# Row maxima transposed by TensorE, and the order of one DMA queue, in a causal attention stage

**Profile.** How to read it: one execution, slowest core, us unless ns; L and a number is a source line. 1 busy time by engine, 2 the same in 40 slices (tenths; PEclk the granted TensorE clock), 3 DMA queues, 4 the chain that set the end, 5 groups by cost and what they waited for, 6 DMA issues and landing times. The chain is left out here.

```text
span 1564.9 us, 29799 instructions
## 1 busy us (share of the span) xinstructions
PE 1260.7 (81%) x9076; PEld 902.8 (58%) x9078; DVE 1007.8 (64%) x2707; ACT 818.8 (52%) x1788; POOL 813.9 (52%) x1489
## 2 busy tenths in 40 slices
PE   2898998899898889988988921969988898989850
PEld 1555554455555555555554511868888787888740
DVE  3666666566565656656665538857777676767558
ACT  0355554455454455545544622957666666666540
POOL 1244444445444444545344557048877877777750
PEclk9999999999999999999999965989999999989985
DMA  3223332432333233323324124001111111111219
GB/s 84 93 76 109 96 102 68 116 106 84 86 104 94 68 114 108 94 76 109 102 57 120 35 76 112 0 28 42 42 40 39 42 39 37 36 39 39 40 38 311
DMA packets 153304, 121.24 MB, mean 77 GB/s; under 512 B 84584, under 2 KB 113520, under 8 KB 153200
## 3 DMA queue, kind: packets, MB, share of 16 engines
q1 hardware_dynamic: 141680, 96.86, 21.7%
q0 software_dynamic: 9216, 18.89, 4.4%
q10 hardware_dynamic: 2304, 4.20, 0.7%
HBM read 71.12 MB, written 48.76 MB: 77 GB/s over the span
## 5 line engine op out<-in xcount | busy, mean ns | idle before, releaser
L519 DVE TENSOR_REDUCE neg_max<-sa 128x2 fp32r<-128x1024 f32 (+3 forms) x512 | 411.5, 815 | 320.8 <-PE sa L364 320.4
L460 ACT ACTIVATE probs<-st 128x384 f32<-128x384 f32 (+1 forms) x768 | 403.5, 527 | 405.9 <-PE st L376 400.4
L309 POOL TENSOR_SCALAR_AFFINE_SELECT probs<-probs 128x128 f32<-128x128 f32 (+1 forms) x768 | 249.9, 332 | 377.5 <-ACT probs L460 376.5
L376 PE MATMUL st<-q_stack,k_pad 128*128 128x256 f32 (+2 forms) x1024 | 367.8, 401 | 2.2 <-ACT probs L460 1.7
L361 PE MATMUL sa<-k_pad,q_stack 128*128 128x256 f32 (+2 forms) x1024 | 281.5, 357 | 94.1 <-DMA k_pad<-k_scratch 91.4
L376 PEld LDWEIGHTS st<-q_stack,k_pad 128*128 128x128 f32 x1024 | 177.7, 194 | 150.4 <-ACT probs L460 87.1
L361 PEld LDWEIGHTS sa<-k_pad,q_stack 128*128 128x128 f32 x1024 | 182.4, 200 | 119.4 <-DMA k_pad<-k_scratch 101.4
L389 PE MATMUL pv<-probs,v_aug 128*32 128x512 f32 (+3 forms) x2048 | 205.9, 476 | 0.0
L987 POOL DMA_INDIRECT xg<-xn_scratch,from_row x144 | 155.8, 1082 | 94.1 <-DVE from_row L1130 50.9
L1034 PE MATMUL up<-xt_hi,w_cur 128*128 128x256 f32 x576 | 175.4, 304 | 8.5 <-issue 3.8
L1000 POOL DMA_INDIRECT y_scratch<-z,to_row x144 | 155.7, 1081 | 35.9 <-issue 35.6
(11 more groups left out here) (173 smaller groups left out, 1543.2 us busy)
## 6 DMA issues: line engine op xcount, KB each, us to landing
q_stack<-q_scratch SPq DMA_DIRECT2D x64, 256.0 KB, 2.8
k_pad<-k_scratch SPq DMA_DIRECT2D x256, 64.0 KB, 2.4
q_scratch<-q_hi SPq DMA_DIRECT2D x32, 256.0 KB, 2.9
k_scratch<-k_hi SPq DMA_DIRECT2D x32, 256.0 KB, 3.3
y<-y_scratch SPq DMA_DIRECT2D x16, 512.0 KB, 5.7
q_scratch<-q_lo SPq DMA_DIRECT2D x17, 256.0 KB, 2.9
k_scratch<-k_lo SPq DMA_DIRECT2D x17, 256.0 KB, 3.6
x_row<-L_attn_x SPq DMA_DIRECT2D x16, 256.0 KB, 3.0
```

The source lines that it names most:

```text
L309: pool.affine_select(out=blk, in_=blk, compare_op=ALU.is_ge, fill=0.0, base=0, pattern=[[0, w], [1, P]], channel_multiplier=-1).then_inc(m ...
L376: last = nc.tensor.matmul(st[:, t % 2, at:at + w], k_pad[:, G * g + j, kk * P:(kk + 1) * P], q_stack[:, g, S - w:S], start=True, stop=True)
L460: nc.scalar.activation(probs[:, n % 2, j, lo:lo + w], st[:, k % 2, at:at + w], ACT.Exp).then_inc(exp_done, 1)
L519: V.tensor_reduce(neg_max[:, n % 2, 0:G * NT].rearrange("p (j i) -> p j i", i=NT) [:, 2 * pair:2 * pair + 2, i], sa[:, k % 2, :, 0:(i + 1) ...
```

**Old kernel.**

- time, median of 3: 1582.14 us (1577.86 to 1582.15)
- profiled execution, its own time: 1566.68 us
- its span: 1564.9 us
- PE busy: 1260.7 us (81%)
- PE weight loads busy: 902.8 us (58%)
- DVE busy: 1007.8 us (64%)
- ACT busy: 818.8 us (52%)
- POOL busy: 813.9 us (52%)
- granted TensorE clock, mean: 0.912 of full speed

**Computes.**

```python
x = x + attn(layernorm(x), W_qkv, W_out)
# attn, cut:
qkv = jnp.einsum('bsd,ndh->bnsh', x, W_qkv)
q, k, v = jnp.split(qkv, 3, axis=-1)
attn = jnp.einsum('bnqh,bnkh->bnqk', q, k) * scale
attn = jax.nn.softmax(attn + mask, axis=-1)          # mask: causal, -1e10
out = jnp.einsum('bnqk,bnkh->bnqh', attn, v)
out = out.reshape(B, -1, S)
return jnp.einsum('bds,nhd->bsd', out, W_out)
x = x + experts(layernorm(x), ...)                   # not touched
```

**Modification.** The maxima are kept without padding, transposed by TensorE (mT) into an unused part of the PSUM tile sa, copied out by VectorE (mE), and moved with one store (mW) and one load for the four heads (mR). In the token order the group's loads (SR) stand first in a slot; mT and mE come after B2, mW after PV1 and mR after A5 or B10; in slot 0 AR and XL move behind mW. The six stores of terms become four, two of which write the same source twice by a broadcast.

```diff
@@ -45,7 +45,7 @@
         xn2_d = nc.dram_tensor("xn2_scratch", (BATCHES * S, D), F32).ap()
         q_d = nc.dram_tensor("q_scratch", (NH * HD, C, S), F32).ap()
         k_d = nc.dram_tensor("k_scratch", (NH * HD, C, S), F32).ap()
-        max_d = nc.dram_tensor("max_scratch", (2, P, R), F32).ap()
+        max_d = nc.dram_tensor("max_scratch", (2, G, S), F32).ap()
         att_d = nc.dram_tensor("att_scratch", (2, 2, NH, S // HD, 4 * HD), F32).ap()
 
         ident = sb("ident", [P, P])
@@ -79,8 +79,8 @@
         q_stack = sb("q_stack", [P, NG, S], F32R)
         k_pad = sb("k_pad", [P, NH, S], F32R)
         v_aug = sb("v_aug", [P, 2, NT, NH, R])
-        neg_max = sb("neg_max", [P, 2, R], F32R)
-        neg_maxT = sb("neg_maxT", [P, 2, R])
+        neg_max = sb("neg_max", [P, 2, G, NT], F32R)
+        neg_maxT = sb("neg_maxT", [G * NT, 2, P])
 
         PT_OFF = [0, 512, 1024, 896]
         PT_COLS = 1280
@@ -118,7 +118,7 @@
         max_stored = sem("max_stored")
         max_landed = [sem(f"max_landed{g}") for g in range(NG)]
         sa_written, sa_read = sem("sa_written"), sem("sa_read")
-        maxT_done = sem("maxT_done")
+        maxT_written, maxT_done = sem("maxT_written"), sem("maxT_done")
         st_written, exp_done, masked = sem("st_written"), sem("exp_done"), sem("masked")
         pv_written, pv_read = sem("pv_written"), sem("pv_read")
         rden_done, rscale_done, on_done = sem("rden_done"), sem("rscale_done"), sem("on_done")
@@ -131,12 +131,12 @@
 
 
         SLOT = {
-            0: "mT SR A0 B0 PV0 B1 A1 B2 AR XL A2 B3 PV1 B4 A3 B5 V A4 B6 PV2 B7 A5 B8 PV3 B9 out A6 B10 OT RC A7 B11 ON",
-            1: "mT SR A0 B0 PV0 B1 A1 B2 A2 B3 PV1 B4 A3 B5 A4 B6 PV2 B7 ln2 A5 B8 PV3 B9 rs2 A6 B10 OT RC A7 B11 zn ON",
-            2: "mT SR A0 B0 PV0 B1 A1 B2 zT A2 B3 PV1 B4 A3 B5 ln A4 B6 PV2 B7 LG A5 B8 PV3 B9 rs1 A6 B10 LGa OT RC A7 B11 xn ON",
-            3: "mT SR A0 B0 PV0 B1 A1 B2 xT A2 B3 PV1 B4 A3 B5 Q A4 B6 Ql PV2 B7 A5 B8 K PV3 B9 A6 B10 Kl ST OT RC A7 B11 ON",
+            0: "SR A0 B0 PV0 B1 A1 B2 mT mE A2 B3 PV1 mW AR XL B4 A3 B5 V A4 B6 PV2 B7 A5 B8 PV3 B9 out A6 B10 mR OT RC A7 B11 ON",
+            1: "SR A0 B0 PV0 B1 A1 B2 mT mE A2 B3 PV1 mW B4 A3 B5 A4 B6 PV2 B7 ln2 A5 mR B8 PV3 B9 rs2 A6 B10 OT RC A7 B11 zn ON",
+            2: "SR A0 B0 PV0 B1 A1 B2 zT mT mE A2 B3 PV1 mW B4 A3 B5 ln A4 B6 PV2 B7 LG A5 mR B8 PV3 B9 rs1 A6 B10 LGa OT RC A7 B11 xn ON",
+            3: "SR A0 B0 PV0 B1 A1 B2 xT mT mE A2 B3 PV1 mW B4 A3 B5 Q A4 B6 Ql PV2 B7 A5 mR B8 K PV3 B9 A6 B10 Kl ST OT RC A7 B11 ON",
         }
-        AHEAD = {"SR": 4, "A": 3, "mT": 2, "B": 1, "PV": 0, "OT": 0, "RC": 0, "ON": 0}
+        AHEAD = {"SR": 4, "A": 3, "mT": 2, "mE": 2, "mW": 2, "mR": 2, "B": 1, "PV": 0, "OT": 0, "RC": 0, "ON": 0}
         BATCH_OF = {"ln": 2, "rs1": 2, "xn": 2, "xT": 2, "Q": 2, "Ql": 2, "K": 2, "Kl": 2, "ST": 2, "V": 1, "XL": 0,
                     "AR": -1, "out": -1, "ln2": -1, "rs2": -1, "zn": -1, "zT": -1, "LG": -1, "LGa": -1}
         FIRST = "ln rs1 xn xT Q Ql K Kl ST SR0 SR1 SR2 SR3 V"
@@ -180,15 +180,17 @@
                 if b > 0:
                     for g in range(NG):
                         sp.wait_ge(stacked[g], 16 * (1 + G) * b)
-                for half, (hi, lo, to, terms) in enumerate(((q_hi, q_lo, q_d, (0, 1, 0)), (k_hi, k_lo, k_d, (0, 0, 1)))):
+                for half, (hi, lo, to, hi_rows, lo_row) in enumerate(((q_hi, q_lo, q_d, slice(0, 3, 2), 1),
+                                                                      (k_hi, k_lo, k_d, slice(0, 2), 2))):
                     sp.wait_ge(hi_done, 2 * b + half + 1)
                     sp.wait_ge(lo_done, 2 * b + half + 1)
-                    for c in range(TERMS):
-                        sp.dma_start(to[:, c, :], (hi, lo)[terms[c]][:, :].bitcast(F32)).then_inc(qk_stored, 16)
+                    sp.dma_start(to[:, hi_rows, :], hi[:, :].bitcast(F32).unsqueeze(1).broadcast_to([P, 2, S]))\
+                        .then_inc(qk_stored, 16)
+                    sp.dma_start(to[:, lo_row, :], lo[:, :].bitcast(F32)).then_inc(qk_stored, 16)
 
             def load_group(n):
                 b, g = n // NG, n % NG
-                sp.wait_ge(qk_stored, 16 * 2 * TERMS * (b + 1))
+                sp.wait_ge(qk_stored, 16 * 4 * (b + 1))
                 if b > 0:
                     sp.wait_ge(st_written, NB_ * (n - NG + 1))
                 sp.dma_start(q_stack[:, g, :].bitcast(F32), q_d.rearrange("m c s -> (m c) s")[P * g:P * g + P, :])\
@@ -222,18 +224,16 @@
                 elif kind == "XL":
                     sp.dma_start(x_all[:, n * NT:(n + 1) * NT, :],
                                  x[n, :, :].rearrange("(p t) d -> p t d", t=NT)).then_inc(x_all_loaded[n % 2], 16)
-                elif kind == "mT":
-                    g = n % NG
+                elif kind == "mW":
                     sp.wait_ge(maxT_done, n + 1)
                     if n >= 2:
-                        sp.wait_ge(max_landed[(n - 2) % NG], 16 * G * ((n - 2) // NG + 1))
-                    sp.dma_start(max_d[n % 2, :, :], neg_maxT[:, n % 2, :]).then_inc(max_stored, 16)
+                        sp.wait_ge(max_landed[(n - 2) % NG], 16 * ((n - 2) // NG + 1))
+                    sp.dma_start(max_d[n % 2, :, :].rearrange("j (i q) -> (j i) q", i=NT), neg_maxT[:, n % 2, :])\
+                        .then_inc(max_stored, 16)
+                elif kind == "mR":
                     sp.wait_ge(max_stored, 16 * (n + 1))
-                    by_u = max_d[n % 2, :, :].rearrange("(u m) r -> m u r", m=R)
-                    for j in range(G):
-                        sp.dma_start(q_stack[R * j + MROW:R * j + MROW + 1, g, :].bitcast(F32)
-                                     .rearrange("p (i u r) -> p i u r", i=NT, r=R),
-                                     by_u[NT * j:NT * j + NT, :, :].unsqueeze(0)).then_inc(max_landed[g], 16)
+                    sp.dma_start(q_stack[MROW::R, n % NG, :].bitcast(F32), max_d[n % 2, :, :])\
+                        .then_inc(max_landed[n % NG], 16)
                 elif kind == "ON":
                     b, g = n // NG, n % NG
                     sp.wait_ge(on_done, n + 1)
@@ -369,7 +369,7 @@
 
                 third, j, g = t // G, HEAD_OF[t % G], n % NG
                 if t == 0:
-                    pe.wait_ge(max_landed[g], 16 * G * (n // NG + 1))
+                    pe.wait_ge(max_landed[g], 16 * (n // NG + 1))
                 if n > 0 or t >= 2:
                     pe.wait_ge(exp_done, NB_ * n + t - 1)
                 for kk, at, w in ([(0, 0, 512)], [(1, 0, 384)], [(3, 0, 256), (2, 256, 256)])[third]:
@@ -403,6 +403,11 @@
                     b_step(n, k)
                 elif kind == "PV":
                     pv_part(n, k)
+                elif kind == "mT":
+                    pe.wait_ge(sa_read, NA * (n + 1) + (1 if n + 1 < GROUPS_ALL else 0))
+                    nc.tensor.transpose(sa[0:G * NT, 0, 1, S - P:S],
+                                        neg_max[:, n % 2, :, :].bitcast(F32).rearrange("p j i -> p (j i)"),
+                                        ident[:, :]).then_inc(maxT_written, 1)
                 elif kind == "xT":
                     misc_free("xT", n)
                     pe.wait_ge(ln1_done, n + 1)
@@ -440,7 +445,7 @@
                     nc.scalar.activation(xnT[:, :], misc[:, :], ACT.Copy).then_inc(xT_done, 1)
                 elif kind in ("Q", "K"):
                     if kind == "Q" and n > 0:
-                        act.wait_ge(qk_stored, 16 * 2 * TERMS * n)
+                        act.wait_ge(qk_stored, 16 * 4 * n)
                     act.wait_ge(misc_written, misc_use(kind, n))
                     dst, scale = (q_hi, SCALE) if kind == "Q" else (k_hi, 1.0)
                     nc.scalar.activation(dst[:, :], misc[:, :], ACT.Copy, scale=scale).then_inc(hi_done, 1)
@@ -486,7 +491,6 @@
 
             V.memset(q_lo[:, :].bitcast(F32), 0.0)
             V.memset(k_lo[:, :].bitcast(F32), 1.0)
-            V.memset(neg_max[:, :, :].bitcast(F32), 0.0)
             V.memset(k_pad[:, :, :].bitcast(F32), 0.0)
             V.memset(v_aug[:, :, :, :, :], 0.0).then_inc(v_zero, 1)
             dve.wait_ge(v_zero, 1)
@@ -516,14 +520,15 @@
                 elif kind == "A":
                     i, pair = NT - 1 - k // 2, k % 2
                     dve.wait_ge(sa_written, NA * n + k + 1)
-                    V.tensor_reduce(neg_max[:, n % 2, 0:G * NT].rearrange("p (j i) -> p j i", i=NT)
-                                    [:, 2 * pair:2 * pair + 2, i],
+                    V.tensor_reduce(neg_max[:, n % 2, 2 * pair:2 * pair + 2, i],
                                     sa[:, k % 2, :, 0:(i + 1) * P], AX.X, ALU.max, negate=True).then_inc(sa_read, 1)
-                elif kind == "mT":
-                    dve.wait_ge(sa_read, NA * (n + 1))
+                elif kind == "mE":
+                    dve.wait_ge(maxT_written, n + 1)
+                    if n + 1 < GROUPS_ALL:
```

(3 more changed lines are left out.)

**Outcome.** The edit saved 6.7% of the run time.

| | before | changed |
|---|---|---|
| time, median of 10 executions each | 1581.15 us (1570.89 to 1590.84) | 1475.67 us (1461.86 to 1485.18) |
| ratio | | 0.9327 (95%: 0.9289 to 0.9364) |
| span of the profiled execution | 1564.9 us | 1478.2 us |
| attention stage: start of its last score matmul | 905.8 us | 805.1 us |
| TensorE's waits for k_pad, attention | 91.4 us in 43 | 5.7 us in 1 |

The ratio goes by the executions in the faster of the program's two states, so it is not quite the quotient of the medians (one of the changed kernel's ten, 1485.18 us, was in the slower). The change is faster by 6.7%, and all of that lies in the attention stage: its last score matmul starts 100.7 us earlier (905.8 less 805.1). The part behind it differed the other way in these two executions (659.1 us, then 673.1), so the spans of the two profiles differ by less than the timed runs do.

What follows compares the result with a forecast made beforehand. It took TensorE, busy 0.89 or more, to bound the attention stage. Sum: 1582 - 91 (k_pad waits) - 15 (clock) + 20 (transpositions) + 24 (late maxima) = 1520 us, 8 times in 10 between 1488 and 1558.

Steps and rivals of the forecast that it cites:

- 15 us back from the clock: Attention stage, first matmuls after a wait: they run at the lower clock; some 15 us expected back.
- 20 us for TensorE's transpositions: TensorE, each of 64 groups: an added transposition and weight load, 17 us at 272 ns, near 20 with gaps.
- all 91 us of waits for k_pad go: First score matmul of a group: loads issued about 5.2 us earlier take off all 91 us of waits.
- the way to end slower: Sync queue: load of maxima late in all 64 groups, 3 us each, 192 us against 106 gained, about 1,690 us.
- The waits for the maxima: Loads of maxima, now last in the queue, land late in 16 groups, 1.5 us each: 24 us added.
- The four stores for six: Stores of terms: four in place of six move the same bytes and save little.

**Why the prediction was wrong.**

The forecast was 1520 us (range 1488 to 1558) from 1582; 1475.67 us was measured, from 1581.15. The direction was right. The forecast gain was 62 us and the measured one 105. Two terms of its sum were mis-sized, what the lower clock costs above all, and its largest term was put down to the wrong part of the change.

**The main cause.** The kernel issues its transfers on one sync queue, in rounds, one for each group of four heads. TensorE needs a round's last load, and in 43 of 64 groups it waited for it. Four loads of the row maxima held the queue for 2.59 us a round; one load holds it for about 0.54. With that one edit alone, on the kernel before, the time was 0.9379 of before (0.9332 to 0.9425), against 0.9327 (0.9289 to 0.9364) for the whole change. TensorE's waits for k_pad, the load that it needs for a group's first scores, fell from 91.4 to 30.6 us, and the clock stayed up.

**The first term that was mis-sized: 15 us back from the clock; it was about 37.** The attention stage shortened by 101 us (866 to 765). TensorE's idle time gave 69 of them, its busy time 32. The granted clock was at its lower level for 92.2 us of the stage before and for 10.2 after, and TensorE was busy for 83.7 and for 10.2 of them. The forecast looked at the first matmuls behind a wait alone:

```profile
499.26 1.22 PE L361 MATMUL sa<-k_pad,q_stack 128*128 128x512 f32 x2 [2.11 <-DMA k_pad<-k_scratch]
...
501.18 1.72 PE L389 MATMUL pv<-probs,v_aug 128*32 128x512 f32 x8
```

The first line took 0.73 us where the wait was short. But the clock was still at its lower level in the second line, whose eight matmuls took 1.07 us at 467.41 us of the changed kernel, at full clock. If half of the time at the lower level is lost, that is 42 us before and 5 after, 37 us. This is an estimate, and a run bears it out: the kernel with the one edit of the single load, which asks the same matmuls of TensorE as the kernel before, was busy 67.4 us less at the lower level (83.7 to 16.3) and 36.9 us less in all (773.1 to 736.2). The Trainium skill, "TensorE: Matmul & The Clock Gate", section "HAM oscillation — how this bites in real kernels", describes this pattern: waits for DMA between bursts of matmuls let the clock fall to half, and the next burst starts cold. This trace agrees, with a mean clock of 0.95 against 0.99.

**The second term that was mis-sized: 20 us for TensorE's transpositions; they cost some 5 to 8.** The forecast took a transposition's duration, 272 ns, as its price. The trace shows 280 ns each and 17.9 us in all, but the durations of neighbouring matmuls overlap, and at 459.30 us of the changed kernel the next one starts 0.02 us behind a transposition. With the time at the lower level counted half, TensorE was busy 728, 728, 730 and 731 us in the four kernels measured without the transposition, and 735, 736, 737 and 737 us in the four with it. The difference is about 7 us, 0.1 us for each of 64. That too is an estimate, from one trace of each kernel.

**The argument that failed: the change puts the group's loads ahead of the maxima in the queue, 5.2 us earlier, so all 91 us of waits for k_pad go.** They did go in the changed kernel (91.4 to 5.7 us), so this term came out nearly right. But the order alone does not do it: with nothing but the loads moved to the front, the kernel took 1.0105 of before (1.0062 to 1.0149). The 5.2 us were handed to the maxima, which then came last, and TensorE waited 84.0 us for them in 36 groups. The forecast named this as the way to end slower, at 3 us a group, and counted only 24 us for it, in one group of four. That one load now stands for four was in no term of the sum. On the kernel before, with the group's loads first, it took the waits for the maxima from 84.0 us to 20.8; in the changed kernel they were 16.5 us, and 30.4 with four loads again. The single load on the kernel before gave 0.9379 in the old order and 0.9433 with the group's loads first. The order is worth something only together with the later transposition: with the loads put last in the changed kernel the ratio was 0.9755, as the store of maxima then waits in the queue (134.6 us in all) for TensorE's transposition, with the group's loads behind it.

**The terms that held.** The waits for the maxima were forecast at 24 us and measured 16.5. The four stores for six were to "save little", and with six put back the ratio was 0.9276 (0.9228 to 0.9323), no loss that can be seen.

With the measured terms the sum is 1581 - 86 (waits for k_pad) - 32 (busy time, the clock and the transpositions together) + 16 (waits for the maxima) = 1479 us, against 1475.67 measured. The forecast had +5 for busy time, 15 back and 20 added: those 37 us are most of the 44 that it missed.

**What stays open.** The new layout of the maxima makes each load cheap even when there are four (249 ns each against 604), and with four such loads the changed kernel still had a ratio of 0.946. Whether four cheap loads would give as much in the old order was not tried, so the layout alone has no price of its own. Nor was the transposition by TensorE put alone into the kernel before.

**What to carry to other kernels.**

When an engine waits for one item of a queue that works round by round, count the issue time of the whole round, not only what stands ahead of that item: moving it forward can hand the wait to whatever then comes last. Merging small transfers shortens the round for every item. And price a wait of TensorE above its length: here the stage shortened by 1.4 to 1.7 us for each 1.0 us of waiting removed, as the clock stayed up. The sum of the waits is not the whole price, though. With the loads merely moved to the front, TensorE waited 7 us more, but the clock was at its lower level for 130 us instead of 92, and the stage was 20 us longer.

**What the runs showed of the hardware.**

- An issue on the sync queue cost by its shape more than by its bytes: 2 KB gathered from runs of 128 bytes took 604 ns, 2 KB of one contiguous row 249 ns, 8 KB in four such contiguous rows 506 ns, and 8 KB gathered from runs of 128 bytes into four partitions 537 ns. The Trainium skill, "DMA: Bandwidth & Descriptors", section "Issuing engines are not separate DMA queues", says that the time on the sequencer to start a DMA is usually small relative to the DMA itself. One such issue was 0.60 us, a quarter of the 2.4 us from issue to landing of a k_pad load. But four in a row took 2.59 us, as long as a landing, and cutting them to one was the gain. So where small transfers stand in a row on one queue, the measurement decides against leaving their issue out.
- A mean clock of 0.95 looks like a loss of 5% of the stage, and about that it was: with the same matmuls, TensorE's busy time fell by 36.9 of 773 us as the mean rose to 0.99, about 0.55 us for each us less of work at the lower level.
- The durations of matmuls in the profile overlap, so one cannot be taken as the price of adding a matmul: a transposition was shown with 280 ns and cost about 0.1 us.
